# Four conditioned transformer layers: in the attention of layers 1 and 3, VectorE's order within a block is changed and layer 3's blocks are written out

## Chip, cores and metric

The kernel runs on one core of a Trainium2 chip. The metric is the device time of one execution in microseconds; the time given is the median of several runs. The engines are named as in the profile: PE is TensorE's matrix product and PEld its weight load, DVE is VectorE, ACT ScalarE, POOL GpSimd, SP SyncE, which here issues the transfers.

## What is computed

Four layers work in turn on `x` of 64 sequences x 64 tokens x 256 channels in float32, each with an attention and an MLP, both with a residual; a table computed from `cond` gives scale, shift and (in layers 2 and 3) gate per sequence. Layers 1 and 3 have 16 heads of width 16. Layer 3's attention, cut to what matters here:

```python
h = _modulate(_layernorm(x), shift_msa, scale_msa)
qkv = h @ qkv_w.T + qkv_b            # 16 heads of 16 channels
attn = einsum('bhnd,bhmd->bhnm', q, k) * HD ** (-0.5)
attn = where(mask, attn, -1e9); attn = softmax(attn, axis=-1)
out = einsum('bhnm,bhmd->bhnd', attn, v) -> (b, n, 256)
x = x + gate_msa[:, None, :] * (out @ proj_w.T + proj_b)
```

Layer 1 has an RMS norm, no mask and no gate, and turns q and k by a rotary table: neighbouring channels are swapped, multiplied by sines and added to the rows multiplied by cosines.

## The kernel before

The tokens are cut into 8 blocks of 8 sequences (512 tokens). There are eight phases, an attention and an MLP for each layer. In a phase the work of a block is cut into stages such as `stats`, `norm`, `scores` 0 to 7; `order_of` (L75 on) returns for each phase one list of stages, and every engine runs through the same list and issues its own share of each stage, in order. A stage in the list belongs to the running block (`own`), to the one before (`prev`) or to the one after (`nxt`), so three blocks overlap. Nothing but this list sets the order; engines wait for each other at semaphores, in order, so an instruction that waits holds up all that follow it on its engine.

`run_phases` writes out the first and the last block of each phase. The six between are a hardware loop, except in the phases named in `UNROLLED` (0 and 4: the attention of layers 0 and 2), which are written out. At the turn from an attention to its MLP the last block's `prev` stages ("ending") are interleaved with the first two products `up` of the MLP, at the places that `UP_AFTER` names: in layers 1 and 3 behind `merge` and behind `proj`.

In the attention of layers 1 and 3 the 16 heads and 8 sequences of a block make 8 score tiles, which PE computes in pairs (stage `pair` 0, 2, 4, 6; L719, in layer 3 with a product for the mask ahead, L708) into two banks. The stages around the change are:

- `scores` k on VectorE: row maximum `mx` of tile k (L1230), then `pb` = scores - maximum (L1233). It waits for the pair, and gives the bank back for the next pair.
- `probs_t` k: PE turns `pb` (L758), ScalarE takes the exponential into `pt` (L996). There is one bank for it.
- `pv` k: PE multiplies `pt` with the values (L777). At odd k VectorE takes the reciprocal of the row sums, `ri` (L1252), and writes the heads `on` (L1257).
- `merge` (block before): PE turns `on` (L799), ScalarE and VectorE split the result in two halves `at_hi` (L1003) and `at_lo` (L1264).
- `stats` (block after): VectorE computes mean and variance, `st`, `mv`, `ms` (L1137 to L1150), GpSimd raises to the power -1/2, `rstd` (L1365). `norm`: VectorE writes the normalised rows `xn` (L1155, L1157). `turn`: PE turns them (L678), VectorE scales, `hm` (L1165), GpSimd shifts (L1370). `split`: ScalarE and VectorE make the two halves `h_hi` (L909) and `h_lo` (L1176) that PE's products of q, k and v read.
- q and k (block after): in layer 3 VectorE takes q off PE's bank (`q`, L1199) and ScalarE spreads the heads (`qb`, L967); in layer 1 ScalarE writes `rows` (L915), a transfer swaps them, GpSimd adds the rotary part.
- `proj` (block before): PE's output product (L636 to L638, from `at_hi`, `at_lo`), and in the same stage its evacuation `y`, by ScalarE in layer 1 (L1013), by VectorE with the gate in layer 3 (L1297). `back`: PE turns `y` (L843) and VectorE adds it to `xres` (L1310).
- `share`, `load`: GpSimd splits a part of the next phase's weights, SP fetches one.

In the MLP `up` k fills a bank, ScalarE and VectorE make the two halves `hid_hi` (L1031) and `hid_lo` (L1285), and `down` k multiplies them.

Of the kernel before, what the change touches and what calls it, by code (L numbers as in the profile page):

```python
# [44 lines left out]
PAIRS = 8  # L45
HID = 8
# [31 lines left out]
def order_of(kind, layer):  # L78
# [10 lines left out]
    prev = lambda s, k=0: (s, k, -1)  # L89
    own = lambda s, k=0: (s, k, 0)  # L90
    nxt = lambda s, k=0: (s, k, 1)
# [8 lines left out]
                own("exp"), own("share"), own("bias"), nxt("load")]  # L100

    if layer == 1:
        return [own("pair", 0), own("scores", 0), prev("probs_t", 7), prev("pv", 6), own("v", 0), prev("pv", 7),
                own("scores", 1), own("probs_t", 0), own("v_out", 0), own("v", 1), own("v_out", 1), nxt("stats"), own("pair", 2),
                own("scores", 2), own("probs_t", 1), nxt("norm"), prev("merge"), own("q_out", 1), own("pv", 0),
                own("scores", 3), own("probs_t", 2), nxt("turn"), own("pv", 1), nxt("split"), prev("proj"), own("pair", 4),
                own("scores", 4), own("probs_t", 3), nxt("q", 0), nxt("q_swap", 0), nxt("k", 0), nxt("k_swap", 0), own("pv", 2),
                own("share"), nxt("load"),
                own("scores", 5), own("probs_t", 4), nxt("q_cos", 0), nxt("k_cos", 0), nxt("q_rot", 0), nxt("k_rot", 0),
                own("pv", 3), own("pair", 6),  # L110
                own("scores", 6), own("probs_t", 5), nxt("q_out", 0), nxt("q", 1), nxt("q_swap", 1), nxt("k", 1),
                nxt("k_swap", 1), own("pv", 4),
                own("scores", 7), own("probs_t", 6), nxt("q_cos", 1), nxt("k_cos", 1), nxt("q_rot", 1), nxt("k_rot", 1),
                own("pv", 5), prev("back")]
    if layer == 3:
        return [own("mask", 1), own("pair", 0), own("scores", 0), prev("probs_t", 7), prev("pv", 6), own("v", 0), prev("pv", 7),
                own("scores", 1), own("probs_t", 0), own("v_out", 0), own("v", 1), own("v_out", 1), nxt("stats"), own("pair", 2),
                own("scores", 2), own("probs_t", 1), nxt("norm"), prev("merge"), own("pv", 0),
                own("scores", 3), own("probs_t", 2), nxt("turn"), own("pv", 1), nxt("split"), prev("proj"), own("pair", 4),
                own("scores", 4), own("probs_t", 3), nxt("q", 0), nxt("q_out", 0), nxt("k", 0), nxt("k_out", 0), own("pv", 2),  # L120
                own("share"), nxt("load"),
                own("scores", 5), nxt("mask", 0), own("probs_t", 4), own("pv", 3), own("pair", 6),
                own("scores", 6), own("probs_t", 5), nxt("q", 1), nxt("q_out", 1), nxt("k", 1), nxt("k_out", 1), own("pv", 4),
                own("scores", 7), own("probs_t", 6), own("pv", 5), prev("back")]
# [5 lines left out]
    for p in range(2, PAIRS):  # L130
        turn = [nxt("turn")] if p == 6 else []
# [8 lines left out]

TABLE_AFTER, TABLES = ("k", 1), 7
TABLE_BANKS = (3, 5)
UNROLLED = (0, 4)

UP_AFTER = {0: [("divide", 0), ("divide", 0)], 1: [("merge", 0), ("proj", 0)],
            2: [("pv", 7), ("proj", 7)], 3: [("merge", 0), ("proj", 0)]}
# [50 lines left out]
def build(nc, x_in, cond_in, mask_k_in, mask_q_in, vec_in, modw_in, weights_in, out, phases=len(PHASES)):  # L197
# [10 lines left out]
    def n_at(name, ph, b, k):  # L208
        return b * counts_of(*PHASES[ph]).get(name, 0) + (CREDIT + before[name][ph] + k)

    with ExitStack() as ctx:
# [127 lines left out]
        scores = [psum[:, S_BANK + i, :] for i in range(2)]  # L339
# [37 lines left out]
        def run_phases(stage_of, engine, before_loop=None, ahead=False):  # L377


            orders = [order_of(*key) for key in PHASES[:phases]]  # L380

            def stages(ph, offset):
# [4 lines left out]
            for ph in range(phases):  # L387
# [463 lines left out]
        def _(act):  # L851
# [32 lines left out]
            def stage_of(ph, s, k, b):  # L884
                kind, layer = PHASES[ph]
# [31 lines left out]
                elif (s in ("q", "k", "v") if layer in (0, 2) else s in ("q_out", "k_out", "v_out")) and kind == "attn":  # L917
# [51 lines left out]
                elif s == "exp":  # L969
                    if layer == 0:  # L970
                        act.wait_ge(sem["shifted"], n_at("shifted", ph, b, 2))
                        for g in range(2):
                            rows = slice(g * S, (g + 1) * S)
# [31 lines left out]
                elif s == "pv" and layer == 2:  # L1005
# [1 line left out]
                    act.wait_ge(sem["proj"], n_at("proj", ph, b, k - 1))  # L1007
                    nc.scalar.activation(by_half(at_hi[:, slot, :]), pair_heads(slot).rearrange("p x (t q) -> p x t q", q=S),
                                         ACT.Copy).then_inc(sem["att_hi"], 1)
                elif s == "proj" and layer == 1:  # L1010
                    act.wait_ge(sem["w_full"], n_at("w_full", ph, b, 2))
                    for m in range(DC):
                        nc.scalar.activation(y[:, m, :], wide[:, m, :], ACT.Identity,  # L1013
# [18 lines left out]
                elif s == "down" and k == HID - 1 and layer in (0, 1):  # L1032
                    act.wait_ge(sem["down"], n_at("down", ph, b, HID))
                    act.wait_ge(sem["back"], n_at("back", ph, b, 0))
                    for m in range(DC):
                        nc.scalar.activation(y[:, m, :], wide[:, m, :], ACT.Identity,
                                             bias=col(f"d{layer}", m)).then_inc(sem["out_rows"], 1)

            run_phases(stage_of, act)


        @block.vector
        def _(dve):
# [75 lines left out]
            def stage_of(ph, s, k, b):  # L1119
                kind, layer = PHASES[ph]  # L1120
                c, j, slot = k // 4, k % 4, k % 2
                scale, shift, gate = MOD[PHASES[ph]]
# [80 lines left out]
                elif s == "scores" and layer == 0:  # L1203
# [5 lines left out]
                    for g in range(2):  # L1209
                        rows = slice(g * S, (g + 1) * S)  # L1210
# [64 lines left out]
                elif s == "up":  # L1275
                    if layer == 1:
# [228 lines left out]
```

## Time and profile before

| what | value |
|---|---|
| median of 3 runs | 2072.29 us (2070.89 to 2072.79) |
| the profiled execution | 2072.03 us, of which the span from first to last instruction 2070.2 us |
| granted clock of PE, mean | 0.992 |

| stretch of the span, us | PE busy | DVE busy | ACT busy | POOL busy | PE clock |
|---|---|---|---|---|---|
| layer 0, 0 to 340 | 324.88 | 216.56 | 165.99 | 100.03 | 1.00 |
| layer 1 attention, 340 to 608 | 232.74 | 202.34 | 142.43 | 127.38 | 0.96 |
| layer 1 MLP, 608 to 900 | 285.18 | 170.88 | 105.30 | 35.46 | 1.00 |
| layer 2 attention, 900 to 1395 | 480.27 | 261.06 | 234.29 | 89.22 | 1.00 |
| layer 2 MLP, 1395 to 1587 | 189.12 | 122.75 | 103.23 | 23.98 | 1.00 |
| layer 3 attention, 1587 to 1872 | 250.88 | 203.73 | 128.60 | 59.33 | 0.98 |
| layer 3 MLP, 1872 to 2070.2 | 191.07 | 115.09 | 91.67 | 7.42 | 0.99 |

The second table is read by rows: what is missing from PE's busy time to the length of the stretch is time in which PE waited, 35.3 us in layer 1's attention and 34.1 us in layer 3's. PE's clock is given as a share of full speed (2.4 GHz); its other level is half of it.

### The profile page before, as it was taken

The page shows a single profiled execution, that of the slowest core. Times are in us where ns is not written, and L with a number is a line of the kernel's source. Part 1 is how long each engine was busy: PE and PEld are TensorE (multiplying, and loading weights), DVE is VectorE, ACT ScalarE, POOL GpSimd, SP SyncE. Part 2 cuts the span into 40 slices and gives each one's busy share as a digit, 9 for nine tenths or more (in the row PEclk, how much of TensorE's full clock was granted, in tenths as well). Part 3 has the DMA queues.
Part 4 walks back from the last instruction along what each step waited for, and adds up shares of the span by engine and source line. Part 5 has one row for each costly group of instructions (what it writes and reads, how often), then busy time and mean ns, then how long its engine had stood idle before and what let it go on. Part 6 is the DMA issues. An engine that isn't in the chain of part 4 may idle for free.

```text
span 2070.2 us, 50466 instructions
## 1 busy us (share of the span) xinstructions
PE 1954.2 (94%) x19108; PEld 1605.9 (78%) x19108; DVE 1292.4 (62%) x2508; ACT 971.5 (47%) x1567; POOL 442.8 (21%) x409
## 2 busy tenths in 40 slices
PE   7999998989889999999999999999999898989998
PEld 6888886777777888877777777778887677767887
DVE  6766665777775565635555545556665777775664
ACT  4445555555543333344444444445446444434543
POOL 4541114545421010101111111110011312110000
PEclk9999999999999999999999999999999999999999
DMA  6000000101100000000000000000000000000000
GB/s 234 16 15 12 8 8 29 58 28 56 40 27 21 11 20 10 15 6 7 7 2 7 7 7 7 4 2 16 5 5 8 13 6 10 5 6 11 20 20 31
DMA packets 23990, 42.50 MB, mean 21 GB/s; under 512 B 2354, under 2 KB 13106, under 8 KB 23474
## 3 DMA queue, kind: packets, MB, share of 16 engines
q1 hardware_dynamic: 23858, 40.65, 6.0%
q8 instruction: 94, 1.54, 0.3%
q14 instruction: 38, 0.31, 0.0%
HBM read 28.06 MB, written 4.19 MB: 16 GB/s over the span
## 4 chain that ended last, share of the span: by engine, by line
PE 74%; DVE 13%; issue 6%; ACT 3%; POOL 2%; DVEq 1%; DMA 0%; POOLq 0%; SPq 0%; ACTq 0%
PE psum L636 20%; PE psum L638 19%; PE psum L637 19%; PE psum L758 3%; PE psum L843 2%; DVE pb L1233 2%; DVE mx L1230 2%; PE psum L777 2%; PE psum L678 2%; PE psum L745 2%; PE psum L791 1%; DVE xn L1155 1%; PE psum L719 1%; POOL hm L1370 1%; DVE hm L1165 1%
## 5 line engine op out<-in xcount | busy, mean ns | idle before, releaser
L636 PE MATMUL psum<-h_hi,w_lo 128*128 128x512 f32 x1056 | 433.1, 410 | 34.4 <-DVE h_lo L1176 22.4
L638 PE MATMUL psum<-h_hi,w_hi 128*128 128x512 f32 x1056 | 416.4, 394 | 0.0
L637 PE MATMUL psum<-h_lo,w_hi 128*128 128x512 f32 x1056 | 415.4, 393 | 0.0
L1285 DVE TENSOR_TENSOR hid_lo<-hid,hid_hi 128x512 fp32r<-128x512 f32 x256 | 193.1, 754 | 256.3 <-ACT hid_hi L1031 256.2
L1365 POOL TENSOR_TENSOR rstd<-ms,half_t 128x4 f32<-128x4 f32 x64 | 65.1, 1017 | 949.9 <-DVE ms L1150 538.5
L636 PEld LDWEIGHTS psum<-h_hi,w_lo 128*128 128x128 f32 x1056 | 200.0, 189 | 86.1 <-issue 30.6
L1031 ACT ACTIVATE hid_hi<-hid 128x512 fp32r<-128x512 f32 x256 | 161.8, 632 | 219.8 <-PE psum L638 128.9
L638 PEld LDWEIGHTS psum<-h_hi,w_hi 128*128 128x128 f32 x1056 | 200.3, 190 | 44.2
L637 PEld LDWEIGHTS psum<-h_lo,w_hi 128*128 128x128 f32 x1056 | 200.9, 190 | 36.4
L1230 DVE TENSOR_REDUCE mx<-psum 128x8 f32<-128x512 f32 x192 | 132.0, 688 | 139.5 <-PE psum L745 112.9
L1026 ACT ACTIVATE hid<-psum,vec 128x512 f32<-128x512 f32 x192 | 131.8, 686 | 167.4 <-PE psum L638 156.5
L636 PE MATMUL psum<-hid_hi,w_lo 128*128 128x512 f32 x512 | 199.7, 390 | 0.1
L638 PE MATMUL psum<-hid_hi,w_hi 128*128 128x512 f32 x512 | 199.6, 390 | 0.0
L637 PE MATMUL psum<-hid_lo,w_hi 128*128 128x512 f32 x512 | 199.2, 389 | 0.0
L1389 POOL TENSOR_TENSOR pb<-pb,ri 128x512 f32<-128x512 f32 x72 | 75.1, 1043 | 373.7 <-DVE ri L1245 373.7
L758 PE MATMUL psum<-vec,pb 128*128 128x128 f32 x800 | 128.4, 283 | 22.8 <-DVE pb L1233 9.6
L1233 DVE TENSOR_TENSOR pb<-psum,mx 128x512 f32<-128x512 f32 x192 | 132.8, 692 | 6.6
L996 ACT ACTIVATE pt<-psum 128x512 f32<-128x512 f32 x128 | 76.4, 597 | 124.0 <-PE psum L758 120.0
L909 ACT ACTIVATE h_hi<-hm 128x512 fp32r<-128x512 f32 x120 | 71.5, 627 | 124.6 <-POOL hm L1370 77.6
L1176 DVE TENSOR_TENSOR h_lo<-hm,h_hi 128x512 fp32r<-128x512 f32 x120 | 89.5, 777 | 57.0 <-ACT h_hi L909 54.8
L758 PEld LDWEIGHTS psum<-vec,pb 128*128 128x128 f32 x800 | 88.3, 141 | 44.7 <-issue 17.7
L636 PEld LDWEIGHTS psum<-hid_hi,w_lo 128*128 128x128 f32 x512 | 96.1, 188 | 20.6 <-DVE hid_lo L1285 0.5
(143 smaller groups left out, 3583.9 us busy)
## 6 DMA issues: line engine op xcount, KB each, us to landing
swapped<-rows SPq DMA_DIRECT2D x64, 128.0 KB, 2.0
stage<-in_w_dram SPq DMA_DIRECT2D x24, 256.0 KB, 2.8
stage<-in_w_dram SPq DMA_DIRECT2D x8, 512.0 KB, 3.7
out_dram<-xres SPq DMA_DIRECT2D x8, 512.0 KB, 2.9
xres<-in_x_dram SPq DMA_DIRECT2D x1, 3072.0 KB, 16.4
modw_mod<-in_modw_dram SPq DMA_DIRECT2D x2, 1536.0 KB, 18.1
stage<-in_w_dram SPq DMA_DIRECT2D x8, 384.0 KB, 3.4
stage<-in_w_dram SPq DMA_DIRECT2D x8, 192.0 KB, 2.3
```

The source lines that it names most:

```text
L636: nc.tensor.matmul(dst, s_lo, m_hi, start=start and j == 0, stop=False)
L637: nc.tensor.matmul(dst, s_hi, m_lo, start=False, stop=False)
L638: ins = nc.tensor.matmul(dst, s_hi, m_hi, start=False, stop=stop and j == len(pairs) - 1)
L758: ins = nc.tensor.transpose(dst[:, t * P:(t + 1) * P], pb[:, slot, t * P:(t + 1) * P], ident)
L996: nc.scalar.activation(pt[:, slot, :], probs_tp, ACT.Exp, scale=SCORE_SCALE[layer]).then_inc(sem["probs_t"], 1)
L1026: nc.scalar.activation(hid32[:, slot, :], scores[slot], func, bias=col(f"u{layer}", k)).then_inc(sem["hid32"], 1)
L1031: nc.scalar.activation(hid_hi[:, slot, :], hid32[:, slot, :], ACT.Copy).then_inc(sem["hid_hi"], 1)
L1176: nc.vector.tensor_tensor(lo[:, m, :], hm[:, m, :], hi[:, m, :].bitcast(F32), ALU.subtract).then_inc(sem["h"], 1)
L1230: nc.vector.tensor_reduce(top, sc, AX.X, ALU.max).then_inc(sem["row_max"], 1)
L1233: nc.vector.tensor_tensor(dst, sc, top, ALU.subtract).then_inc(sem["shifted"], 1)
L1285: nc.vector.tensor_tensor(hid_lo[:, slot, :], hid32[:, slot, :], hid_hi[:, slot, :].bitcast(F32), ALU.subtract).then_inc(sem["hid"], 1)
L1389: nc.gpsimd.tensor_tensor(ap, ap, inv, ALU.mult).then_inc(sem["divided"], 1)
```

## The change

In both attention phases VectorE's order changes: `scores` 1 comes directly behind `scores` 0, `stats` of the next block directly behind it, ahead of `pv` 7 of the block before, and `norm` ahead of `scores` 2. The evacuation of the output rows leaves the stage `proj` for a stage of its own, `rows`, which stands behind `scores` 5. Phase 6, layer 3's attention, is written out. PE's and GpSimd's orders stay as they are. Line numbers of the new kernel are higher by 2 from L103 on.

```diff
     if layer == 1:
-        return [own("pair", 0), own("scores", 0), prev("probs_t", 7), prev("pv", 6), own("v", 0), prev("pv", 7),
-                own("scores", 1), own("probs_t", 0), own("v_out", 0), own("v", 1), own("v_out", 1), nxt("stats"), own("pair", 2),
-                own("scores", 2), own("probs_t", 1), nxt("norm"), prev("merge"), own("q_out", 1), own("pv", 0),
...
+        return [own("pair", 0), own("scores", 0), prev("probs_t", 7), own("scores", 1), nxt("stats"), prev("pv", 6), own("v", 0),
+                prev("pv", 7),
+                own("probs_t", 0), own("v_out", 0), own("v", 1), own("v_out", 1), nxt("norm"), own("pair", 2),
...
-                own("share"), nxt("load"),
-                own("scores", 5), own("probs_t", 4), nxt("q_cos", 0), nxt("k_cos", 0), nxt("q_rot", 0), nxt("k_rot", 0),
+                own("scores", 5), own("share"), nxt("load"),
+                prev("rows"), own("probs_t", 4), nxt("q_cos", 0), nxt("k_cos", 0), nxt("q_rot", 0), nxt("k_rot", 0),
...
-UNROLLED = (0, 4)
+UNROLLED = (0, 4, 6)
...
-                elif s == "proj" and layer == 1:
+                elif s == "rows" and layer == 1:
                     act.wait_ge(sem["w_full"], n_at("w_full", ph, b, 2))
...
-                elif gate is not None and ((s == "proj" and (layer == 3 or k == PAIRS - 1)) or (s == "down" and k == HID - 1)):
+                elif gate is not None and ((s == "rows" and layer == 3) or (s == "proj" and layer == 2 and k == PAIRS - 1) or (s == "down" and k == HID - 1)):
```

Layer 3's list changes at the same places.

VectorE in layer 3, from `scores` 0 of a block on; before, the last block, which is written out (the loop's body has the same order of these instructions, with address rows between):

```order
L1230 TENSOR_REDUCE mx<-psum 128x8
L1233 TENSOR_TENSOR pb<-psum,mx 128x512
L1252 RECIPROCAL ri<-psum 128x16
L1257 TENSOR_TENSOR on<-psum,ri 128x4x64
L1230 TENSOR_REDUCE mx<-psum 128x8
L1233 TENSOR_TENSOR pb<-psum,mx 128x512
L1137 BN_STATS st<-xres 128x6 x4
L1141 BN_AGGR mv<-st 128x2 x4
L1150 TENSOR_SCALAR ms<-mv 128x4
L1230 TENSOR_REDUCE mx<-psum 128x8
L1233 TENSOR_TENSOR pb<-psum,mx 128x512
L1157 TENSOR_SCALAR xn<-xres,mv,rstd 128x256 x4
```

The same place now, in a block that was in the loop:

```order
L1232 TENSOR_REDUCE mx<-psum 128x8
L1235 TENSOR_TENSOR pb<-psum,mx 128x512
L1232 TENSOR_REDUCE mx<-psum 128x8
L1235 TENSOR_TENSOR pb<-psum,mx 128x512
L1139 BN_STATS st<-xres 128x6 x4
L1143 BN_AGGR mv<-st 128x2 x4
L1152 TENSOR_SCALAR ms<-mv 128x4
L1254 RECIPROCAL ri<-psum 128x16
L1259 TENSOR_TENSOR on<-psum,ri 128x4x64
L1159 TENSOR_SCALAR xn<-xres,mv,rstd 128x256 x4
L1232 TENSOR_REDUCE mx<-psum 128x8
L1235 TENSOR_TENSOR pb<-psum,mx 128x512
```

`ri` and `on` of pv 7 moved from behind `scores` 0 to behind `ms`, and `xn` stands directly behind them, with no score tile between `ms` and `xn`.

VectorE in the same block, behind `h_lo`; before, in the loop's body (ISA and REGISTER_ALU rows compute addresses and counts):

```order
L1176 TENSOR_TENSOR h_lo<-hm,h_hi 128x512
L1292 ISA
L1297 ISA
L1297 SCALAR_TENSOR_TENSOR y<-psum,vec,mod 128x512
L1297 ISA
L1297 SCALAR_TENSOR_TENSOR y<-psum,vec,mod 128x512
L1219 REGISTER_ALU
L1229 REGISTER_ALU
L1230 TENSOR_REDUCE mx<-psum 128x8
L1231 REGISTER_ALU
L1233 TENSOR_TENSOR pb<-psum,mx 128x512
```

The same place now:

```order
L1178 TENSOR_TENSOR h_lo<-hm,h_hi 128x512 x2
L1232 TENSOR_REDUCE mx<-psum 128x8
L1235 TENSOR_TENSOR pb<-psum,mx 128x512
L1201 SCALAR_TENSOR_TENSOR q_100<-psum,vec,mask_k_103 128x512
L1232 TENSOR_REDUCE mx<-psum 128x8
L1235 TENSOR_TENSOR pb<-psum,mx 128x512
L1299 SCALAR_TENSOR_TENSOR y<-psum,vec,mod 128x512 x2
L1254 RECIPROCAL ri<-psum 128x16
```

`y` moved from ahead of `scores` 4 to behind `scores` 5, and the address rows are gone.

VectorE at the turn from layer 3's attention to its MLP, before:

```order
L1264 SCALAR_TENSOR_TENSOR at_lo<-psum,vec,at_hi 128x512 x2
L1285 TENSOR_TENSOR hid_lo<-hid_76,hid_hi 128x512
L1297 SCALAR_TENSOR_TENSOR y<-psum,vec,mod 128x512 x2
L1285 TENSOR_TENSOR hid_lo<-hid_76,hid_hi 128x512
L1310 TENSOR_TENSOR xres<-xres,psum 128x1024
```

The same place now:

```order
L1266 SCALAR_TENSOR_TENSOR at_lo<-psum,vec,at_hi 128x512 x2
L1287 TENSOR_TENSOR hid_lo<-hid_76,hid_hi 128x512 x2
L1299 SCALAR_TENSOR_TENSOR y<-psum,vec,mod 128x512 x2
L1312 TENSOR_TENSOR xres<-xres,psum 128x1024
L1287 TENSOR_TENSOR hid_lo<-hid_76,hid_hi 128x512
```

`y` of the last block moved behind the second `hid_lo`; on ScalarE, in layer 1, it moved behind the second `hid_hi` in the same way.

## Rows read from the trace of the kernel before

**Rows 1.** page, part 1: span, then busy us and share of each engine

```profile
span 2070.2 us, 50466 instructions
...
PE 1954.2 (94%) x19108; PEld 1605.9 (78%) x19108; DVE 1292.4 (62%) x2508; ACT 971.5 (47%) x1567; POOL 442.8 (21%) x409
```

**Rows 2.** PE's waits, layer 3, blocks 0-6 (us in total, times, longest)

```profile
PE psum L636 <- DVE h_lo L1176: 7.7, 6, 2.0
PE psum L708 <- DVEq L1235: 5.4, 11, 0.8
PE psum L678 <- DVE xn L1157: 5.4, 6, 0.9
PE psum L758 <- ACT pt L996: 3.1, 5, 0.6
```

**Rows 3.** VectorE's timeline, layer 3, loop block (start us, us, instruction, idle)

```profile
1697.61 0.69 DVE L1230 TENSOR_REDUCE mx<-psum 128x8 f32<-128x512 f32 x1 [0.33 <-PE psum L719]
...
1700.88 0.26 DVE L1252 RECIPROCAL ri<-psum 128x16 f32<-128x16 f32 x1 [1.85 <-PE psum L777]
...
1705.16 0.17 DVE L1150 TENSOR_SCALAR ms<-mv 128x4 f32<-128x4 f32 x1
...
1706.92 1.38 DVE L1157 TENSOR_SCALAR xn<-xres,mv,rstd 128x256 f32 x4 [0.15 <-DVE pb L1233]
...
1711.72 1.29 DVE L1165 TENSOR_TENSOR hm<-psum,mod 128x512 f32<-128x512 f32 x2 [0.45 <-DVE pb L1233]
...
1716.12 1.40 DVE L1297 SCALAR_TENSOR_TENSOR y<-psum,vec,mod 128x512 f32<-128x512 f32 x2
...
1719.26 0.75 DVE L1199 SCALAR_TENSOR_TENSOR q<-psum,vec,mask_k 128x512 f32<-128x512 f32 x1 [0.41 <-DVE pb L1233]
```

**Rows 4.** timeline of GpSimd, the same block

```profile
1705.41 1.02 POOL L1365 TENSOR_TENSOR rstd<-ms,half_t 128x4 f32<-128x4 f32 x1 [14.96 <-DVE ms L1150]
```

**Rows 5.** timeline of VectorE, layer 3, last block, written out

```profile
1850.03 1.29 DVE L1165 TENSOR_TENSOR hm<-psum,mod 128x512 f32<-128x512 f32 x2 [0.23 <-DVE pb L1233]
```

**Rows 6.** timeline of ScalarE, the block of rows 3

```profile
1720.13 2.56 ACT L967 ACTIVATE qb<-q,is_head 128x512 f32<-128x512 f32 x4 [4.21 <-DVE q L1199]
...
1723.52 0.60 ACT L996 ACTIVATE pt<-psum 128x512 f32<-128x512 f32 x1 [0.25 <-ACT kk L960]
```

**Rows 7.** waits of PE, layer 1, blocks 0 to 6

```profile
PE psum L636 <- DVE h_lo L1176: 11.8, 6, 2.8
```

**Rows 8.** timeline of VectorE, layer 1, pv 7 of two loop blocks

```profile
446.52 0.26 DVE L1252 RECIPROCAL ri<-psum 128x16 f32<-128x16 f32 x1 [1.09 <-PE psum L777]
...
512.85 0.26 DVE L1252 RECIPROCAL ri<-psum 128x16 f32<-128x16 f32 x1 [0.52 <-PE psum L777]
```

**Rows 9.** layer 1, two stretches (A:B us, busy us, PEclk, DMA, GB/s)

```profile
462.13:477.70 15.57, 15.57 (x254) 12.47 (x256) 10.73 (x18) 7.29 (x13) 7.67 (x6) 0.89 0.27 93
495.82:510.92 15.10, 14.68 (x259) 12.03 (x260) 10.73 (x17) 7.77 (x13) 7.73 (x6) 1.00 0.28 96
```

**Rows 10.** timeline of PE, layer 3, last block

```profile
1857.04 1.11 PE L758 MATMUL psum<-vec,pb 128*128 128x128 f32 x4 [2.81 <-DVE pb L1233]
```

**Rows 11.** timelines, handover to the MLP: layer 1, then layer 3

```profile
615.90 1.04 PE L843 MATMUL psum<-vec,y 128*128 128x128 f32 x8
...
616.88 0.63 ACT L1031 ACTIVATE hid_hi<-hid 128x512 fp32r<-128x512 f32 x1 [1.46 <-DVE hid L1280]
...
1877.25 1.09 PE L843 MATMUL psum<-vec,y 128*128 128x128 f32 x8
...
1878.61 0.69 DVE L1285 TENSOR_TENSOR hid_lo<-hid,hid_hi 128x512 fp32r<-128x512 f32 x1 [1.42 <-ACT hid_hi L1031]
```

**Rows 12.** layer 2: DMA, PE waits; and page part 6

```profile
q8 instruction: 48, 0.79, 0.7%
...
PE psum L791 <- issue: 1.3, 8, 0.3
...
swapped<-rows SPq DMA_DIRECT2D x64, 128.0 KB, 2.0
```

More of the change, by code:

```diff
@@ L102, in order_of @@
     if layer == 1:
-        return [own("pair", 0), own("scores", 0), prev("probs_t", 7), prev("pv", 6), own("v", 0), prev("pv", 7),
-                own("scores", 1), own("probs_t", 0), own("v_out", 0), own("v", 1), own("v_out", 1), nxt("stats"), own("pair", 2),
-                own("scores", 2), own("probs_t", 1), nxt("norm"), prev("merge"), own("q_out", 1), own("pv", 0),
-                own("scores", 3), own("probs_t", 2), nxt("turn"), own("pv", 1), nxt("split"), prev("proj"), own("pair", 4),
+        return [own("pair", 0), own("scores", 0), prev("probs_t", 7), own("scores", 1), nxt("stats"), prev("pv", 6), own("v", 0),
+                prev("pv", 7),
+                own("probs_t", 0), own("v_out", 0), own("v", 1), own("v_out", 1), nxt("norm"), own("pair", 2),
+                own("scores", 2), own("probs_t", 1), prev("merge"), own("q_out", 1), own("pv", 0), own("scores", 3),
+                own("probs_t", 2), nxt("turn"), own("pv", 1), nxt("split"), prev("proj"), own("pair", 4),
@@ L111, in order_of @@
                 own("scores", 6), own("probs_t", 5), nxt("q_out", 0), nxt("q", 1), nxt("q_swap", 1), nxt("k", 1),
-                nxt("k_swap", 1), own("pv", 4),
-                own("scores", 7), own("probs_t", 6), nxt("q_cos", 1), nxt("k_cos", 1), nxt("q_rot", 1), nxt("k_rot", 1),
-                own("pv", 5), prev("back")]
+                nxt("k_swap", 1), own("pv", 4), own("scores", 7),
+                own("probs_t", 6), nxt("q_cos", 1), nxt("k_cos", 1), nxt("q_rot", 1), nxt("k_rot", 1), own("pv", 5), prev("back")]
@@ L115, in order_of @@
     if layer == 3:
[L116 to L119, printed above, removed]
+        return [own("mask", 1), own("pair", 0), own("scores", 0), prev("probs_t", 7), own("scores", 1), nxt("stats"), prev("pv", 6),
+                own("v", 0), prev("pv", 7),
+                own("probs_t", 0), own("v_out", 0), own("v", 1), own("v_out", 1), nxt("norm"), own("pair", 2),
+                own("scores", 2), own("probs_t", 1), prev("merge"), own("pv", 0), own("scores", 3),
+                own("probs_t", 2), nxt("turn"), own("pv", 1), nxt("split"), prev("proj"), own("pair", 4),
@@ L120, in order_of @@
                 own("scores", 4), own("probs_t", 3), nxt("q", 0), nxt("q_out", 0), nxt("k", 0), nxt("k_out", 0), own("pv", 2),
-                own("share"), nxt("load"),
-                own("scores", 5), nxt("mask", 0), own("probs_t", 4), own("pv", 3), own("pair", 6),
+                own("scores", 5), own("share"), nxt("load"),
+                prev("rows"), nxt("mask", 0), own("probs_t", 4), own("pv", 3), own("pair", 6),
                 own("scores", 6), own("probs_t", 5), nxt("q", 1), nxt("q_out", 1), nxt("k", 1), nxt("k_out", 1), own("pv", 4),
-                own("scores", 7), own("probs_t", 6), own("pv", 5), prev("back")]
+                own("scores", 7),
@@ L125, in order_of @@
+                own("probs_t", 6), own("pv", 5), prev("back")]
     body = [prev("divide", 7), own("scores", 0), prev("pv", 6), own("exp", 0), own("q", 1), own("k", 1), prev("probs_t", 7),
```

## Prediction

> **What bounds the kernel now.** I read first the page's busy times: TensorE (PE) is busy 94% of the span [rows 1], so what can be won is its idle time, and in the two stages the change touches this is above their average (profile table). The second view was the list of PE's waits in the six loop blocks of layer 3's attention [rows 2]: per block 0.28 us and 0.74 us until VectorE has given a score bank back (5.4 us in 11 waits), 0.90 us for the normalised rows `xn`, 1.1 us for `h_lo`, 0.61 us for a `pt` of ScalarE; 21.6 us in all. The third was VectorE's timeline of one such block [rows 3], from the first `mx` (scores 0) at 1697.61: after scores 0 it stands 1.85 us for PE's pv 7 before `ri`, then come scores 1, statistics, scores 2, `xn`, merge, scores 3, `hm`, `h_lo`. PE's two largest waits hang on this chain. Behind `h_lo` stand `y` (output rows), scores 4, `q`, scores 5. In layer 1 the wait for `h_lo` is larger, 11.8 us in 6 [rows 7].
>
> **Layer 3, from scores 0 to h_lo, blocks 1 to 6.** The moved pv 7 finds PE done, so 1.85 us go. Back come 0.2 us between the two score tiles (a wait of that kind is 0.23 [rows 5]; scores 1 followed pv 7 without any) and a new wait: `rstd` on GpSimd takes 1.02 us [rows 4] from the end of `ms`, with about 0.1 us of handover on each side, and scores 2 (two instructions of 0.69) no longer covers it, only pv 7 does, some 0.7 us (0.26 for `ri`, the rest the product): 0.5 us. One more handover of 0.2 follows scores 2. Written-out code has 0.23 us before `hm` where the loop has 0.45 [rows 3, 5]; I give 0.4 us per block to that, at this gap and the two or three like it. GpSimd has no other work there, so nothing queues behind `rstd`. Sum: 1.85 - 0.2 - 0.5 - 0.2 + 0.4 = 1.35, and scores 0 and `h_lo` start about 0.1 us sooner each: 1.6 us. PE has 2.3 us of waiting here (0.28 + 0.90 + 1.13), which is the upper bound; without the written-out credit it is 0.9. PE then waits 0.35 us for scores 2 (which now ends behind `xn`) and 0.35 for `h_lo`. Six blocks: -9.6.
>
> **Layer 3, behind h_lo.** `y`, 1.40 us for two, leaves the place ahead of scores 4. VectorE's `q` started at 1719.26, behind `y` and scores 4; its product is the first that PE makes after `h_lo`, so `q`, then ScalarE's `qb` and, 3.4 us after its start, `pt` [rows 6] all come about 1.2 us sooner relative to PE. PE's wait of 0.74 (scores 5) goes, the 0.61 for `pt` shrinks to some 0.4. `y` now stands ahead of pv 3 and of scores 6, whose PE work starts about as `y` ends; its reader, PE's back, comes a whole q and k product later: nothing. Gain 0.95 (between 0 and 1.35), six blocks: -5.7.
>
> **Layer 3's ends.** Block 0 has no pv 7 to cover `rstd`: +1.2 (0.1 + 1.02 + 0.1). Block 7: PE waits 2.81 us for scores 4 behind `y` [rows 10], after which the clock fell; 1.4 of it goes with `y`, 0.6 from the front, 1.3 from a clock that should stay up (1.4 to 4.5 in all): -3.3.
>
> **A cost at the handover to the MLP.** There the last block's stages are interleaved with the first MLP products: merge, up 0, proj, up 1, back. The new stage `rows` stands behind proj and so behind up 1. On ScalarE (layer 1) and VectorE (layer 3) `y` now follows the second hidden tile, and PE's back, next in PE's queue, waits for `y` with all of the MLP behind it. Layer 3: back started at 1877.25; `hid_lo` ends at 1878.61 + 0.69 = 1879.30, `y` adds 1.40, so back starts at 1880.7: +3.45. Layer 1: `hid_hi` ends at 616.88 + 0.63 = 617.51, two ScalarE instructions of that size follow, back goes from 615.90 to 618.8: +2.9 [rows 3, 11]. The MLP is PE-bound, so neither is caught up. Such a gap can also lower PE's clock: of the two stretches in [rows 9], each behind a wait of about 1.8 us for `h_lo` [rows 7], the first ran at a granted 0.89, the second at 1.00; 0.11 of 15.57 us is 1.7 us of PE's time lost to the lower level (1.2 GHz). The gaps here are longer, so I add 1.7 in layer 3 and, since it may miss the shorter gap, 1.4 in layer 1. Together +9.4; from 6.3 (no clock loss) to 9.8.
>
> **Layer 1.** The front has the same new order, in a loop. VectorE's wait for pv 7 was 1.09 us in blocks with a lowered clock and 0.52 in the others [rows 8]; against it stand 0.2 + 0.5 + 0.2 = 0.9. That is -0.2 for four of the loop blocks and +0.4 for two: nothing. I expect PE's waits to be spread otherwise (by the same durations about 1 us at merge, which now waits for the later pv 7, 1.4 at scores 2, 1.5 at `h_lo`, where 1.8 stood before), so that the clock falls in fewer blocks; such a fall cost 15.57 - 15.10 = 0.47 us [rows 9], two fewer make -1.0 (bounds: two more +1, four fewer -2). ScalarE's `y` goes behind the `rows` of k and ahead of `pt` 4; the q and k products, which PE makes meanwhile, and pair 6 behind them cover it: nothing, and 0.3 us per block if that cover is too short by a quarter of `y`'s 1.26. Block 0: +1.2.
>
> **Instructions.** Writing layer 3 out replaces one loop body by six. Layer 2, written out already, drew 48 instruction transfers in its window, and PE's waits for `issue` there were 1.3 us [rows 12], so I cost the fetching at nothing; the range covers 1.3 us.
> A rule of the Trainium skill speaks otherwise ("Runtime: NRT & Kernel Launch", "Instruction fetch mechanics"): a taken branch whose target has left the fetch window stalls the engine until its code is fetched, while straight code is fetched ahead. By it each turn of the old loop would have cost, and the sum would be larger; the list of PE's waits shows no wait of that kind at the turn [rows 2].
>
> **Sum.** Layer 3: +1.2 - 9.6 - 5.7 - 3.3 = -17.4. Layer 1: +1.2 - 1.0 = +0.2. Handovers +9.4. Total -7.8 against the profiled execution's 2072.03 (span 2070.2 [rows 1] and 1.8 around it): 2064.2. The median is 0.26 above that run, so 2064.5.
>
> **Rivals.**
> A, no gain in layer 3's front: `rstd` or merge takes the place of the wait for pv 7. It needs a wait of over 2 us ahead of `xn`, with 1.02 for the instruction itself; against it: GpSimd idle there. 2064.5 + 9.6 = 2074.
> B, the handover costs nothing, because up 1's tiles come early or PE's lost time is made up in the MLP: 2064.5 - 9.4 = 2055. Against it: the order of the rows, and no wait of PE at back before.
> C, slower: code arrives too late in the written-out blocks. Five more blocks at layer 2's six transfers make 30; if PE stood the 2.0 us that the commonest transfer takes to land [rows 12] at each, +60: 2124. It turns the sign above 7.8 / 30 = 0.26 us each; layer 2 shows 1.3 / 48 = 0.03.
> D, the loop's turns did cost: five turns of 2.0 us would be won besides, 2064.5 - 10 = 2054.5. The list of PE's waits has nothing there [rows 2], so this is unlikely. It is what the rule in "Runtime: NRT & Kernel Launch" of the Trainium skill would give.
>
> **Chances.** Forecast 0.70 (2058 to 2071, mostly below 2068), A 0.12, B 0.10, C 0.05, D 0.03. The range 2054 to 2071 takes in B and D and leaves out A and C, 0.17. Faster or slower by over 0.2% (4.1 us, about what a measurement can tell): faster 0.65 + 0.10 + 0.03 = 0.78; within 0.17 (A and the forecast's upper edge); slower 0.05.
>
> **What would show it.** In the new trace: VectorE's `ri` of pv 7 behind `ms` without a wait, `xn` some 0.5 us behind it waiting for `rstd`; PE's waits for `xn` and for the scores 5 bank gone in layer 3, its blocks some 2.5 us shorter; `q` ahead of `y`; a wait of PE at back of about 3 us at both handovers to the MLP, with the clock at 1.2 GHz behind it; layer 1 about as long as it was. I am wrong if PE has no wait at these two backs, if new waits for `rstd` exceed 1 us, or if waits for `issue` appear in layer 3.

## The result, and the profile after

The changed kernel takes a median of 2063.55 us (2062.58 to 2064.58 in 5 runs) where the kernel before took 2072.29 us in the same comparison: a ratio of 0.996, with a 95% interval of 0.9945 to 0.9974. Forecast were 2064.5 us. That is 8.7 us won, but not term for term as the forecast had it.

The first lines of the page after answer to [rows 1]; the profiled execution took 2064.58 us, 1.8 of it around the span. The last line is from the page's part on DMA queues.

```profile
span 2062.8 us, 49735 instructions
...
PE 1956.3 (95%) x19108; PEld 1611.4 (78%) x19108; DVE 1294.1 (63%) x2508; ACT 971.3 (47%) x1567; POOL 443.9 (22%) x409
...
q8 instruction: 115, 1.88, 0.4%
```

PE does the same 19108 products and waits less. The list of PE's waits in layer 3, blocks 0 to 6 (us in total, times, longest), answers to [rows 2]:

```profile
PE psum L638 <- DVE h_lo L1178: 5.2, 6, 1.0
PE psum L760 <- DVE pb L1235: 4.7, 7, 2.6
```

The waits for `xn`, for the score bank and for `pt` are gone from this stretch, 13.9 us together. The wait for `h_lo` stays, and a wait for the scores is new: 4.7 us, of which 2.65 stand in block 0. How long a block is now is read from PE's timeline, at the first product behind `h_lo` of two neighbouring loop blocks. First the kernel before, then the kernel after:

```profile
1716.33 0.49 PE L636 MATMUL psum<-h_hi,w_lo 128*128 128x512 f32 x1 [1.13 <-DVE h_lo L1176]
...
1750.78 0.49 PE L636 MATMUL psum<-h_hi,w_lo 128*128 128x512 f32 x1 [1.14 <-DVE h_lo L1176]
```

```profile
1684.49 0.50 PE L638 MATMUL psum<-h_hi,w_lo 128*128 128x512 f32 x1 [0.94 <-DVE h_lo L1178]
...
1716.18 0.50 PE L638 MATMUL psum<-h_hi,w_lo 128*128 128x512 f32 x1 [0.96 <-DVE h_lo L1178]
```

34.45 us became 31.69: 2.76 us less in a block. VectorE's timeline of the block after (start, us, instruction, idle time ahead) answers to [rows 3]:

```profile
1698.80 0.69 DVE L1232 TENSOR_REDUCE mx<-psum 128x8 f32<-128x512 f32 x1 [0.34 <-PE psum L721]
...
1700.43 0.69 DVE L1232 TENSOR_REDUCE mx<-psum 128x8 f32<-128x512 f32 x1 [0.21 <-DVE pb L1235]
...
1703.96 0.17 DVE L1152 TENSOR_SCALAR ms<-mv 128x4 f32<-128x4 f32 x1
1704.04 0.25 DVE L1254 RECIPROCAL ri<-psum 128x16 f32<-128x16 f32 x1
...
1705.26 1.38 DVE L1159 TENSOR_SCALAR xn<-xres,mv,rstd 128x256 f32<-128x256 f32 x4 [0.52 <-POOL rstd L1367]
...
1708.48 1.41 DVE L1266 SCALAR_TENSOR_TENSOR at_lo<-psum,vec,at_hi 128x512 fp32r<-128x512 f32 x2 [0.50 <-ACT at_hi L1005]
...
1711.75 1.29 DVE L1167 TENSOR_TENSOR hm<-psum,mod 128x512 f32<-128x512 f32 x2 [0.22 <-DVE pb L1235]
...
1717.87 0.75 DVE L1201 SCALAR_TENSOR_TENSOR q<-psum,vec,mask_k 128x512 f32<-128x512 f32 x1 [0.42 <-PE psum L640]
```

`ri` waits for nothing, the two score tiles stand 0.21 us apart, `rstd` leaves VectorE idle for 0.52 us, the merge (`at_lo`, which needs ScalarE's `at_hi`) for another 0.50, and `q` now waits for PE itself: the rows in front of it no longer hold it up.

At the two handovers to the MLP PE's timeline has what [rows 11] did not, a wait at back, in layer 1 and in layer 3:

```profile
619.22 1.09 PE L845 MATMUL psum<-vec,y 128*128 128x128 f32 x8 [2.66 <-ACT y L1015]
...
1867.09 1.97 PE L845 MATMUL psum<-vec,y 128*128 128x128 f32 x8 [3.57 <-DVE y L1299]
```

The second back takes 1.97 us instead of 1.09. What follows is seen in windows of 10 us close behind each of these backs (A:B; busy us of PE, PEld, DVE, ACT, POOL; granted PE clock as a share of 2.4 GHz; DMA). First the kernel after; then, at the same two backs, the kernel of the first experiment, in which they wait for nothing:

```profile
619.90:629.90 10.00, 10.00 (x40) 7.99 (x38) 2.35 (x3) 1.73 (x3) 0.00 (x0) 0.83 0.00 0
1867.10:1877.10 10.00, 10.00 (x36) 8.41 (x37) 2.56 (x5) 2.53 (x4) 0.00 (x0) 0.71 0.00 0
```

```profile
615.90:625.90 10.00, 9.87 (x45) 7.72 (x43) 4.75 (x9) 2.53 (x4) 0.00 (x0) 1.00 0.01 2
1856.70:1866.70 10.00, 10.00 (x46) 8.25 (x45) 5.86 (x16) 4.50 (x8) 1.38 (x1) 1.00 0.01 2
```

PE is busy throughout in both kernels, but part of the time at 1.2 GHz in the kernel after: 0.17 and 0.29 of 10 us, so 1.7 and 2.9 us of full-speed work not done.

The backs at the two handovers are good marks, since they cut the span into three stretches: A from the start to layer 1's, B from there to layer 3's, C from there to the end. A so holds layer 0 too, B layer 1's MLP and all of layer 2. Per kernel, with the time from one product behind `h_lo` to the next in layer 3's loop blocks:

| kernel | median us | ratio to before (95%) | A | B | C | layer 3 block |
|---|---|---|---|---|---|---|
| before | 2072.29 | | 615.9 | 1261.4 | 193.0 | 34.45 |
| after | 2063.55 | 0.996 (0.9945 to 0.9974) | 619.2 | 1247.9 | 195.7 | 31.69 |
| e1_rows_ahead_of_up1 | 2051.73 | 0.9908 (0.9892 to 0.9925) | 615.1 | 1240.6 | 193.0 | 31.68 |
| e2_written_out_only | 2065.07 | 0.9968 (0.9957 to 0.998) | 617.3 | 1254.2 | 193.0 | 33.57 |
| e3_new_order_in_loop | 2067.42 | 0.9985 (0.9975 to 0.9994) | 617.1 | 1250.7 | 193.0 | 32.38 |
| e4_layer3_alone | 2055.92 | 0.9921 (0.9905 to 0.9938) | 615.7 | 1244.0 | 195.7 | 31.67 |
| e5_rows_behind_proj | 2060.83 | 0.9948 (0.9931 to 0.9965) | 615.9 | 1250.0 | 192.9 | 32.77 |
| e6_norm_behind_scores2 | 2047.44 | 0.9882 (0.9866 to 0.9899) | 612.8 | 1241.3 | 193.0 | 31.80 |
| e7_layer3_alone_rows_ahead | 2051.11 | 0.9902 (0.9885 to 0.9918) | 615.6 | 1241.3 | 193.0 | 31.68 |
| e8_norm_behind_scores2_layer1 | 2047.00 | 0.989 (0.9873 to 0.9906) | 612.1 | 1240.4 | 192.9 | 31.69 |
| e9_layer1_written_out | 2044.55 | 0.9874 (0.9858 to 0.9891) | 609.6 | 1241.2 | 193.0 | 31.68 |

The kernel before had medians of 2070.91 (e1 to e4), 2072.05 (e5 to e7) and 2071.0 us (e8, e9) beside these; C holds layer 3's MLP, which no kernel changes. A, B, C and the block are read from one profiled execution of each kernel, the median is of several; of e3 the fastest of ten was profiled (2062.57 us), of the kernel after the longest of five (2064.58 us).

Differences of about 1 us in A and B say little, since the clock also changes where no edit reaches: the turn from layer 2 to layer 3 (last back of the one to first back of the other) took 29.1 us at a granted clock of 1.00 in six kernels and 29.9 to 30.1 at 0.94 in five (after, e3, e6, e7, e9). Layer 1's attention, in the same code, took 270.6 us before and 273.2 in e2.

### The profile page after: what moved, and what is told of

Read it like the earlier page. It is cut to its first block, busy times and chain, and to the rows that moved or that the text cites. A ratio compares the mean times of both kernels' runs of the same rounds, so it can differ in the third digit from the quotient of the medians.

```text
span 2062.8 us, 49735 instructions
## 1 busy us (share of the span) xinstructions
PE 1956.3 (95%) x19108; PEld 1611.4 (78%) x19108; DVE 1294.1 (63%) x2508; ACT 971.3 (47%) x1567; POOL 443.9 (22%) x409
## 4 chain that ended last, share of the span: by engine, by line
PE 73%; DVE 10%; issue 8%; POOL 6%; ACT 2%; DMA 0%; DVEq 0%; POOLq 0%; SPq 0%; ACTq 0%
PE psum L638 20%; PE psum L640 19%; PE psum L639 19%; PE psum L760 3%; PE psum L845 2%; PE psum L680 2%; PE psum L747 2%; DVE pb L1235 2%; DVE mx L1232 2%; PE psum L793 1%; PE psum L779 1%; POOL swapped L1377 1%; POOL hm L1372 1%; PE psum L721 1%; DVE hm L1167 1%
```

## Experiments

**The handovers without the wait.** In the changed kernel the last block's `rows` go ahead of the second `up`, in both layers:

```diff
-UP_AFTER = {0: [("divide", 0), ("divide", 0)], 1: [("merge", 0), ("proj", 0)],
-            2: [("pv", 7), ("proj", 7)], 3: [("merge", 0), ("proj", 0)]}
+UP_AFTER = {0: [("divide", 0), ("divide", 0)], 1: [("merge", 0), ("rows", 0)],
+            2: [("pv", 7), ("proj", 7)], 3: [("merge", 0), ("rows", 0)]}
```

> The changed kernel, but at both handovers to the MLP the second product `up` is issued behind the new stage `rows` instead of behind `proj`. The theory (the late `y` makes PE wait at back, with all of the MLP behind it, and lowers the clock): both waits of PE at back (2.66 and 3.57 us in the changed kernel) vanish and the low clock behind them too, 6.2 + 3.1 us: 2054 to 2056. Rival 1, only the waits count and the clock falls anyway: 2057. Rival 2, PE's lost time was made up later in the MLP: 2063, no change against the changed kernel.

Measured: 2051.73 us, below the expected range; the kernel before was 1.4 us lower in this comparison too. PE's backs start without a wait:

```profile
615.12 1.03 PE L845 MATMUL psum<-vec,y 128*128 128x128 f32 x8
...
1855.67 1.09 PE L845 MATMUL psum<-vec,y 128*128 128x128 f32 x8
```

Against the kernels before of their own comparisons, e1 wins 19.2 us and the changed kernel 8.7: the two handovers cost some 10.5 us, since e1 differs in nothing but the place of one stage in each ending's list. Each of the two ratios is known to about 3 us only, but the trace of the kernel after gives the same: waits of 2.66 and 3.57, and behind them 1.7 us by the window in layer 1 and 195.7 - 193.0 = 2.7 us by stretch C in layer 3, 10.6 together. Rival B, that the handovers cost nothing, falls.

**Only writing out.** The kernel before with layer 3's attention written out, nothing reordered:

```diff
-UNROLLED = (0, 4)
+UNROLLED = (0, 4, 6)
```

> The kernel before with layer 3's attention written out and nothing else. The theory (written-out code shortens VectorE's gaps by some 0.4 us a block and the starts of scores 0 and `h_lo` by 0.1 each): six blocks of 0.6, 2068.5 (2067 to 2070), PE's waits in layer 3 of the same kinds as before. Rival 1, fetching the longer code costs: 2072 or above, with waits for issue on PE. Rival 2, each turn of the loop had cost a fetch of some 2 us: 2062.

Measured: 2065.07 us, 5.8 less than before, a larger gain than expected (six blocks of 0.6). A block takes 33.57 us, 0.88 less:

```profile
1715.28 0.50 PE L636 MATMUL psum<-h_hi,w_lo 128*128 128x512 f32 x1 [0.80 <-DVE h_lo L1176]
...
1748.85 0.50 PE L636 MATMUL psum<-h_hi,w_lo 128*128 128x512 f32 x1 [0.80 <-DVE h_lo L1176]
```

PE's four waits on VectorE are each a little shorter (`h_lo` 1.13 to 0.80, `xn` 0.90 to 0.72, the bank 0.74 to 0.54 and 0.28 to 0.24), 0.75 of the 0.88. The two at the bank are put down to `issue` here, in which the expectation's first rival would have shown itself:

```profile
1720.62 0.60 PE L708 MATMUL psum<-mask_k_now,mask_q_now 128*128 128x256 bf16 x4 [0.54 <-issue]
```

```profile
1719.77 0.69 DVE L1233 TENSOR_TENSOR pb<-psum,mx 128x512 f32<-128x512 f32 x1
```

The product starts 0.16 us behind the end of the `pb` that gives the bank back, so I read it as the wait for the bank that it was before; it is shorter, not longer. On VectorE some gaps became shorter:

```profile
1710.85 1.29 DVE L1165 TENSOR_TENSOR hm<-psum,mod 128x512 f32<-128x512 f32 x2 [0.22 <-DVE pb L1233]
...
1718.08 0.75 DVE L1199 SCALAR_TENSOR_TENSOR q<-psum,vec,mask_k 128x512 f32<-128x512 f32 x1 [0.21 <-DVE pb L1233]
```

These two were 0.45 and 0.41 us [rows 3]. That the loop's address rows filled them is likely, since these are what writing out takes away; the views do not time those rows.

**The new order, in a loop.** The changed kernel with layer 3 as a loop again:

```diff
-UNROLLED = (0, 4, 6)
+UNROLLED = (0, 4)
```

> The changed kernel with layer 3's attention left as a loop. The theory: the new order carries most of the gain, writing out 0.6 us a block: 2067 (2066 to 2069); VectorE's gaps ahead of `hm` are 0.45 again. Rival 1, writing out costs fetches: below 2063. Rival 2, the gain comes from writing out: 2072 or above.

Measured: 2067.42 us, as expected; VectorE's gap ahead of `hm` is 0.44 us again, and a block takes 32.38 us. From there writing out takes another 0.7, against 0.88 with the old order: the two parts overlap a little. PE waits 3.57 us at layer 3's back here too, yet the clock does not fall behind it:

```profile
1867.81 1.09 PE L845 MATMUL psum<-vec,y 128*128 128x128 f32 x8 [3.57 <-DVE y L1299]
```

```profile
1868.90:1878.90 10.00, 10.00 (x46) 8.25 (x45) 5.31 (x15) 4.26 (x7) 1.38 (x1) 1.00 0.00 0
```

and C is 193.0. So the 2.7 us is not part of each such wait. This is the fastest of e3's ten executions; whether the clock stayed up at this place in the others, with a median 4.9 us longer, is not on record.

**Layer 3 alone.** Layer 1's list as before, its `rows` directly behind `proj` and ahead of the second `up`; layer 3 as in the changed kernel, with its wait at back:

```diff
-        return [own("pair", 0), own("scores", 0), prev("probs_t", 7), own("scores", 1), nxt("stats"), prev("pv", 6), own("v", 0),
+        return [own("pair", 0), own("scores", 0), prev("probs_t", 7), prev("pv", 6), own("v", 0), prev("pv", 7),
...
-UP_AFTER = {0: [("divide", 0), ("divide", 0)], 1: [("merge", 0), ("proj", 0)],
+UP_AFTER = {0: [("divide", 0), ("divide", 0)], 1: [("merge", 0), ("rows", 0)],
```

> The changed kernel with layer 1's list as before (and its `y` in its old place at the handover too). The theory (layer 1's new order gives next to nothing, some 1 us, and its handover costs 2.7 us of waiting and about 1.5 us of clock): 2060 (2059 to 2062). Rival, layer 1's part of the change is a gain: above 2064.

Measured: 2055.92 us, lower than expected, also when 1.4 us are allowed for the kernel before of its comparison: layer 1's part of the change costs more than its handover was thought to.

**Layer 3 alone, without its wait.** The same, with the second `up` behind `rows` in layer 3 as well:

```diff
-            2: [("pv", 7), ("proj", 7)], 3: [("merge", 0), ("proj", 0)]}
+            2: [("pv", 7), ("proj", 7)], 3: [("merge", 0), ("rows", 0)]}
```

> e4_layer3_alone (2055.9 us: layer 1's list as before, layer 3's new) with the second up of layer 3's last block behind rows as well, so that neither handover has y behind the second hidden tile. Theory (layer 3's handover costs 3.4 us of wait and up to 2.7 us of lowered clock): 2055.9 - 3.4 = 2052.5 without and 2049.8 with the clock's part; PE has no wait at back. The difference to e1_rows_ahead_of_up1 (2051.7) is layer 1's new order by itself: by theory it wins 0.5 us (the trace of e1 against that of e4, from the end of layer 0 to layer 1's back), so 2052.2. Rival (the 7.6 us by which e4 was faster than the changed kernel are partly a loss by layer 1's new order inside its blocks, not at its handover): 2049 or less.

Measured: 2051.11 us, 5.9 less against its own kernel before than e4 (20.9 against 15.0 us won): layer 3's handover, wait and clock. C fell by 2.7; B by 2.7 instead of 3.57, since e7's execution lost 1.0 us at the turn from layer 2 to layer 3. Between e7 and e1 lies only layer 1's new order: ratios of 0.9902 and 0.9908, with intervals that overlap almost wholly. Layer 1's order by itself is worth nothing that can be told, so the 6.3 us between e4 (15.0 won) and the changed kernel (8.7) lie, within the measurement's uncertainty, at layer 1's handover. The trace shows 4.4 of them there, 2.66 of waiting and 1.7 of clock.

**The place of the output rows.** e1 with `rows` directly behind `proj` again, in both layers:

```diff
-                own("probs_t", 2), nxt("turn"), own("pv", 1), nxt("split"), prev("proj"), own("pair", 4),
+                own("probs_t", 2), nxt("turn"), own("pv", 1), nxt("split"), prev("proj"), prev("rows"), own("pair", 4),
...
-                prev("rows"), nxt("mask", 0), own("probs_t", 4), own("pv", 3), own("pair", 6),
+                nxt("mask", 0), own("probs_t", 4), own("pv", 3), own("pair", 6),
```

> The new order of scores 1, stats and norm stays, but the output rows y stand directly behind proj again in layers 1 and 3 (and so ahead of the second up, as in the kernel before). Compared with e1_rows_ahead_of_up1 (2051.7 us) only the place of y inside a block differs. Theory (two separate gains in a block of layer 3: about 1.8 us ahead of h_lo from the new order, and 0.95 us behind h_lo from y's place): layer 3's blocks become 32.6 us instead of 31.68, 6 x 0.95 = 5.7 us, and the last block gets 1 to 2 us of its wait for scores 4 back: 2058 to 2060. Layer 1 as in e1. Rival (the front's gain is the whole gain, y's place only moves slack about): blocks of 31.7 us and 2052. Second rival (y's place is worth its whole 1.40 us per block): 2061 or more.

Measured: 2060.83 us, 8.0 more than e1 when each is set against its own kernel before (11.2 and 19.2 us won): 2051.7 + 8.0 is at the upper end of the expected range, the time as measured 0.8 above it. A block takes 32.77 us, 1.09 more than in e1:

```profile
1678.28 0.50 PE L638 MATMUL psum<-h_hi,w_lo 128*128 128x512 f32 x1 [0.94 <-DVE h_lo L1178]
...
1711.05 0.50 PE L638 MATMUL psum<-h_hi,w_lo 128*128 128x512 f32 x1 [0.96 <-DVE h_lo L1178]
```

The step from block 0 to block 1 is the same in both (30.89 us), since block 0 has no output rows of a block before it: five blocks lose, not six. In the last block PE waits for scores 4 longer, in e5 and then in the changed kernel:

```profile
1845.66 1.12 PE L760 MATMUL psum<-vec,pb 128*128 128x128 f32 x4 [2.54 <-DVE pb L1235]
```

```profile
1845.10 0.66 PE L760 MATMUL psum<-vec,pb 128*128 128x128 f32 x4 [1.26 <-DVE pb L1235]
```

The product behind the longer wait takes 1.12 us instead of 0.66, at the lowered clock. From the last loop block's first product behind `h_lo` to the handover e5 takes 56.5 us, e1 52.5. The two stretches as windows, e5 and then e1:

```profile
1809.37:1865.86 56.49, 48.59 (x736) 39.56 (x737) 40.67 (x72) 22.23 (x37) 6.23 (x8) 0.94 0.02 7
```

```profile
1803.21:1855.67 52.46, 45.86 (x737) 37.52 (x737) 40.50 (x72) 22.25 (x37) 6.25 (x8) 1.00 0.02 7
```

Of the 4.0 us 1.3 is waiting (this wait is longer by 2.54 - 1.26), and 2.7 is PE's busy time for the same products, at a granted clock of 0.94 against 1.00. In these two traces five blocks of 1.09 and this 4.0 make 9.5 us; the 8.0 of the medians agrees with that within its uncertainty.

**Covering `rstd`.** e1 with `norm` behind `scores` 2, so that a score tile hides GpSimd's instruction, in both layers:

```diff
-                own("probs_t", 0), own("v_out", 0), own("v", 1), own("v_out", 1), nxt("norm"), own("pair", 2),
-                own("scores", 2), own("probs_t", 1), prev("merge"), own("pv", 0), own("scores", 3),
+                own("probs_t", 0), own("v_out", 0), own("v", 1), own("v_out", 1), own("pair", 2),
+                own("scores", 2), nxt("norm"), own("probs_t", 1), prev("merge"), own("pv", 0), own("scores", 3),
```

> e1_rows_ahead_of_up1 with norm behind scores 2 in layers 1 and 3, so that scores 2 stands between ms and xn and hides GpSimd's rstd (now an idle 0.52 us of VectorE in a loop block of layer 3, 1.14 us in its block 0). Theory (VectorE's chain from scores 0 to h_lo sets PE's wait for h_lo, so what it stands idle counts): layer 3's blocks lose 0.5 us, block 0 some 1.1 us, layer 1 the like where PE waits for h_lo there: 2051.7 - 6 x 0.5 - 1.1 = 2047.6, and 2044 to 2046 if layer 1 gains too. Rival (xn, which ends 0.9 us later by this, is late for PE's turn, as in the kernel before, where PE waited 0.90 us for xn): no gain or a loss, 2051 to 2055, with a wait of PE for xn in each block.

Measured: 2047.44 us, which is the time the theory gave, but not for its reason. Layer 3's loop blocks did not get shorter (31.80 against 31.68 us). VectorE no longer stands for `rstd`; it stands for PE's score tile:

```profile
1727.17 0.69 DVE L1232 TENSOR_REDUCE mx<-psum 128x8 f32<-128x512 f32 x1 [1.01 <-PE psum L721]
```

and PE then for `xn`:

```profile
1730.17 1.09 PE L680 MATMUL psum<-vec,xn 128*128 128x128 f32 x8 [0.43 <-DVE xn L1159]
```

So in layer 3's loop blocks the rival holds, and the 0.52 us of idle VectorE costs nothing that can be had back in this way. Only block 0 gains: from its first back to the first product behind `h_lo` it takes 15.6 us, in e1 16.6. Up to the handover that is lost again: from that back it is 258.4 us in both kernels. The gain is layer 1's: from the last back of layer 0 to the handover it takes 266.4 against 270.3 us (in A 1.6 of this is hidden, by which layer 0 took longer here).

**The same in layer 1 alone.** e1 with `norm` moved in layer 1's list only:

```diff
-                own("probs_t", 0), own("v_out", 0), own("v", 1), own("v_out", 1), nxt("norm"), own("pair", 2),
-                own("scores", 2), own("probs_t", 1), prev("merge"), own("q_out", 1), own("pv", 0), own("scores", 3),
+                own("probs_t", 0), own("v_out", 0), own("v", 1), own("v_out", 1), own("pair", 2),
+                own("scores", 2), nxt("norm"), own("probs_t", 1), prev("merge"), own("q_out", 1), own("pv", 0), own("scores", 3),
```

> e1_rows_ahead_of_up1 with norm behind scores 2 in layer 1 alone; layer 3 keeps norm ahead of scores 2. In e6_norm_behind_scores2, which moved it in both layers, layer 3 was 0.9 us longer than in e1 (back to back over the handovers: 288.4 against 287.4) and layer 1 was 3.9 us shorter (266.4 against 270.3). Theory (norm behind scores 2 helps only where scores 2 has its tile waiting, which is so in layer 1, whose pair 2 comes early, and not in layer 3, where VectorE then stood 1.0 us for PE's pair 2): 2051.7 - 3.9 = 2047.8 against a median of before of 2070.9, loop blocks of layer 1 of 32.3 us where the clock stays up, of layer 3 31.7. Rival (layer 1's gain in e6 was luck of where the clock fell): 2051 to 2052.

Measured: 2047.00 us, ratio 0.989, as the theory had it; the intervals of e6 and e8 overlap widely, so their medians do not tell them apart. Against e1 the ratio's interval overlaps a little, but every time of e8 (2046.6 to 2049.9) is below every time of e1 (2050.5 to 2053.4). The first half of the theory is borne out: layer 1's attention takes 267.5 us, in e1 270.3, and in a loop block PE's wait for scores 2, 1.24 us in e1's layer 1, is gone; 0.36 us for `xn` stands in its place. First e1, then e8:

```profile
452.10 0.65 PE L760 MATMUL psum<-vec,pb 128*128 128x128 f32 x4 [1.24 <-DVE pb L1235]
```

```profile
450.38 1.09 PE L680 MATMUL psum<-vec,xn 128*128 128x128 f32 x8 [0.36 <-DVE xn L1157]
```

The second half is not shown. That B is 0.9 us shorter than in e6 is the turn from layer 2 to layer 3 (29.1 against 30.0 us, by the clock), and e7, whose layer 3 is e1's, has e6's B.

**Layer 1 written out as well.** e8 with one more phase written out:

```diff
-UNROLLED = (0, 4, 6)
+UNROLLED = (0, 2, 4, 6)
```

> e8_norm_behind_scores2_layer1 with layer 1's attention written out too (phase 2). Writing out layer 3 alone, with the old order, took 0.89 us from each of its loop blocks, by shorter gaps between VectorE's instructions (0.45 to 0.22 us ahead of hm, 0.41 to 0.21 ahead of q). Theory (the gain is that of the address rows between VectorE's instructions, and layer 1's VectorE has the same 0.44 us ahead of hm and sets PE's wait for h_lo): 0.3 to 0.6 us in each of six blocks, 2 to 4 us against e8. Rival 1 (layer 1 is bound by ScalarE's rows and PE, so only the waits move): within 1 us of e8. Rival 2 (the written-out code of three attentions is fetched too late): slower than e8, with waits of PE for issue in layer 1.

Measured: 2044.55 us (2044.52 to 2045.8), 2.45 less than e8 in the same comparison, within what the theory gave, and the best of all: 26 us below the kernel before. The ratios' intervals overlap; the single times of the two do not. PE's wait for `h_lo` in a loop block of layer 1, in e8 and then in e9:

```profile
491.54 0.49 PE L638 MATMUL psum<-h_hi,w_lo 128*128 128x512 f32 x1 [1.83 <-DVE h_lo L1178]
```

```profile
490.39 0.50 PE L638 MATMUL psum<-h_hi,w_lo 128*128 128x512 f32 x1 [1.46 <-DVE h_lo L1178]
```

0.37 us less per block. More code is fetched, 135 transfers by the page's part on DMA queues against 94 in the kernel before; PE's waits for `issue` in layer 1's loop blocks come to 0.2 us:

```profile
q8 instruction: 135, 2.21, 0.4%
```

```profile
PE psum L721 <- issue: 0.2, 1, 0.2
```

## Why the forecast came out as it did

The time fell close to the forecast, and that is partly luck: two terms were too small on opposite sides. Layer 3 won more, and the handovers cost more. Against e1, where nothing hides at the handovers, the forecast of layer 3 and layer 1 together was -17.2, and 19.2 us were won.

- **Layer 3, scores 0 to `h_lo`.** The steps are nearly as put: `ri` without a wait, 0.21 between the score tiles, 0.52 us for `rstd` against 0.5; but the handover behind scores 2 is 0.50 us (`at_lo`), where 0.2 was put. From the start of scores 0 to `hm` VectorE took 14.11 us before, 13.74 in e2 and 12.95 in e5 and the kernel after: 1.16 less, where the sum was 1.35. Writing out gave 0.37 of it (0.4 was credited), the order 0.79. That a block still won 1.68 (34.45 to 32.77, e5) where 1.6 was forecast comes from outside this stretch: writing out gave the whole block 0.88 with the old order and 0.7 with the new, so its credit was too small. The order alone, from e2 (33.57) to e5 (32.77), won 0.80; 0.9 was forecast without the credit.
- **Behind `h_lo`.** 0.95 forecast, 1.09 measured between e5 and the new place, but in five blocks, not six: 5.5 against 5.7 us. A block is 2.76 us shorter where 2.55 was forecast. Which wait would be left was put wrongly: PE's wait for `h_lo` was to fall to 0.35 and one for `pt` to stay at 0.4; `h_lo` stands at 0.95, and that for `pt` is gone. (For scores 2 0.35 was forecast; it is 0.30.) By the six steps from block 0 to block 6 layer 3 won 16.8 us where 15.3 was forecast.
- **Block 0.** +1.2 forecast. PE now waits 2.65 us for scores 2 there, which stands behind `xn`, and 0.41 for `h_lo`, where it was 2.02; PE's first product behind `h_lo` comes 1.05 us later, counted from the last back ahead of layer 3's attention (1568.96 to 1613.61 before, 1568.23 to 1613.93 in e1). VectorE stands 1.14 us for `rstd` there, as forecast. This term was right.
- **Block 7.** -3.3 forecast. From block 6's product behind `h_lo` to the handover it was 57.6 us before and 52.5 in e1: -5.1. The wait for scores 4 fell from 2.81 to 1.26, by 1.55 where 1.4 was forecast. The clock's share was taken as 1.3 of a range up to 4.5; PE was busy for 48.7 us in this stretch before and for 45.9 in e1, with the same products, so it was 2.8 in these two executions. With the credit for written-out code this is the largest miss. The size of the fall varies: e2, which has the old order here, took 55.5 us with 47.7 busy.
- **The handovers.** +9.4 forecast, some 10.5 measured (e1). The waits were put right, 2.66 and 3.57 us against 2.9 and 3.45. The clock behind layer 3's back was mis-sized: 1.7 forecast, 2.7 by stretch C; behind layer 1's the window shows 1.7 against 1.4. It need not fall each time, as e3's profile shows.
- **Layer 1.** +0.2 forecast in all; e7 and e1 differ by nothing that can be told. From the first to the last of the seven products behind `h_lo` it took 199.9 us before and 198.8 after, -1.2 where -1.0 was forecast. So close an agreement is luck: the same stretch in the same code took 202.2 us in e2. PE's waits are spread as forecast, in a loop block 0.90 us at merge, 1.24 for scores 2 and 1.67 for `h_lo` (forecast 1, 1.4 and 1.5); the clock is lowered in three of the six steps where it was in four, and two fewer were forecast.
- **Rivals C and D.** No wait for `issue` came up in layer 3's loop blocks; in the last block one of 0.49 us at the score bank bears that name, again 0.16 us behind the end of `pb`. The 21 more transfers of instructions cost nothing that shows. Nor did the loop's turns cost 2.0 us each. The Trainium skill ("Runtime: NRT & Kernel Launch", "Instruction fetch mechanics") lets an engine stall at a taken branch whose target has left its window; here writing out gave 0.88 us per block, of which 0.75 is PE's waits on VectorE, spread over four places, so at most 0.13 us is left for a stall of PE at the turn. VectorE's first instruction of a turn stands 0.33 us in the loop and 0.34 written out.

In sum layer 3 gave -20.8 (B of e1 against before) where -17.4 was forecast, layer 1 about nothing, and the handovers took 10.5 back. By the medians 8.7 us are left, by these figures 10.3; the difference is within the interval of the ratio.

## What to carry to other kernels

When an instruction moves to a later stage of a list, look at every place where the list is cut and joined with another: the change won some 19 us in the blocks and lost some 10.5 of them at two joints, each decided by one entry of a table. Hide a short instruction of a helper engine only behind work whose input is already there; in layer 3 the same move that paid in layer 1 exchanged one wait for another. A loop's cost is to be looked for in the gaps ahead of many instructions of the engine that others wait for, not at the turn alone.

## What was not expected of the hardware

Writing layer 3 out, by which gaps of 0.41 and 0.45 us ahead of VectorE's instructions became 0.21 and 0.22, was worth 0.7 to 0.9 us a block, about as much as the reordering ahead of `h_lo` (0.80). And the same wait of PE, 3.57 us at the same product, was followed by a stretch at 1.2 GHz in the profiled execution of the changed kernel and in that of e4 (C 195.7 us) and by none in that of e3 (C 193.0 us); what decides it was not tried.
